# The last expert weighed ahead of its second layer, and two steps in halves, in a fused conv, attention and mixture-of-experts kernel

## The chip, the cores and the metric

The kernel runs on all 8 cores of one Trainium2 chip, one image of the batch on each core, with the same weights. Its time is the device time of the slowest core, in microseconds (us). A core has TensorE (matrix products into PSUM), VectorE, ScalarE and GpSimd (elementwise work), and SyncE, whose queue issues most of the DMAs. Each engine runs its own list of instructions in order; semaphores tie the lists together.

## The reference

Input x is 8 images of 128 channels by 16x16 pixels. All of it is float32. Three layers follow one another, each added to its input:

```
x = x + conv_block(groupnorm(x))            # norm, 1x1 convs, depthwise 3x3, linear attention, silu, 1x1 conv
t = tokens(x)                               # 256 tokens of 128 channels
t = t + attention(layernorm(t))             # 8 heads, local windows of 17 and 16 window tokens
t = t + experts(layernorm(t))

# experts: softmax gate over 8 experts, the two largest kept (comb, zero for the others)
for e in range(8):
    h = gelu(xf @ W1[e] + b1[e])            # 128 -> 512, exact gelu
    y = h @ W2[e] + b2[e]                   # 512 -> 128
    acc = acc + comb[:, e, None] * y
```

Every expert is computed for every token; `comb` is the token's share of expert e, which is zero for most.

## The kernel before, in words

A core holds its image as one tile, 128 channels on the partitions and 256 pixels (tokens) along the row. Nothing is looped over in memory: the kernel is a single pass, written out by hand in one block per engine (`block.sync`, `block.tensor`, `block.scalar`, `block.gpsimd`, `block.vector`), with a `wait_ge` ahead of an instruction wherever another engine has to be done. The order of the lines in a block is the order in which the engine works; there is no planner. PSUM has eight banks, `bank[0]` to `bank[7]`, and `P[i]` is the first 256 columns of bank i. `half(h)` is the slice of 128 columns h.

**Second norm** (lines 534 to 565 of TensorE, 812 to 829 of ScalarE, 1064 to 1074 of VectorE). It normalises X1 = X + conv output over the channels. TensorE makes the centered X1 in `P[3]` as the sum of two products: `center` times X (line 540), issued ahead of the linear attention's product (line 543), and the folded output projection times `silu` (line 548). ScalarE loads its function table for logarithm and exponential after SiLU (line 815), squares `P[3]` (line 818), copies a piece of expert weights (line 775), and, when TensorE has averaged the squares over the channels (line 553), takes logarithm and exponential (lines 753 and 755), which gives the reciprocal root. VectorE multiplies (line 1074), giving `hn`, which the attention's projections read. All of these are whole, 256 columns. The first norm and the third one already work by column halves, with `square_halves` and `rsqrt_halves`; the two halves of their centered input lie in different banks.

**Experts** (lines 655 to 735 of TensorE). For expert e, `hidden(e)` makes the four tiles of the hidden layer in `P[0]` to `P[3]`, each of 128 hidden channels by 256 pixels. A product of full precision is made of three fast passes on values split in a high and a low part (line 658 for the first layer, line 682 for the second). ScalarE applies GELU into `hid` (line 881); VectorE casts and subtracts to get the high and low parts (lines 1184 and 1193). `output(e - 1)` follows `hidden(e)` on TensorE. Expert e's output lies in bank 4 + e % 4. The last expert is different: its second layer reads the unsplit float32 `hid` and weights in full-precision products, two passes each (line 734).

**Weighing.** The gate's shares go out to device memory and come back spread over the partitions as `share` (lines 428 to 431), 256 columns for each expert. `weigh(e)` on VectorE (line 1200) makes `prod_y` = (output + b2) x share; the dictionary `WEIGHED_AFTER` puts the weighing of experts 0 to 5 among the splits of experts 4 to 6. GpSimd adds experts 0 to 5 to X2 (line 992). VectorE weighs and adds the last two (lines 1259 to 1263), and SyncE stores X2 with one DMA (line 435) and waits for it.

Of the kernel before, what the change touches and what calls it, by code (L numbers as in the profile page):

```python
# [18 lines left out]
ALU = mybir.AluOpType  # L19
# [4 lines left out]
C = 128  # L24
# [18 lines left out]
NE = 8  # L43
# [56 lines left out]
def hybrid_kernel(nc, x_d, const_d, rows_d, taps_d, conv_d, attn_d, bv_d, gate_b_d, expert_d, comb_d, out_d):  # L100
    with ExitStack() as ctx:
# [100 lines left out]
        with ExitStack() as convs:  # L202
# [7 lines left out]
        hid_split = [split(f"hid_split{k}", C, FT * PIX) for k in range(2)]  # L210
        prod_y = [sb(f"prod_y{k}", C, PIX) for k in range(Y_BANKS)]
# [15 lines left out]
        centered, sq_ready, var_ready, log_ready, rstd_ready = sems("centered sq_ready var_ready log_ready rstd_ready")  # L227
# [28 lines left out]
            "h_ready gelu_done gelu_hi hid_hi hid_lo y_done weighted added")  # L256
        ROOT, SHIFT_STEP, GATE_STEPS = 4, 6, 16
# [143 lines left out]

        Y_HALVES, VAR_HALVES = (bank[3], bank[2]), (bank[4], bank[5])
# [16 lines left out]
        def _(sp):  # L419
# [14 lines left out]
            sp.wait_ge(added, NE)  # L434
            sp.dma_start(out_d, X2[:, :]).then_inc(stored, 16)
            sp.wait_ge(stored, 16)
# [3 lines left out]
        def _(pe):  # L440
# [99 lines left out]
            mm(P[3], center[:, :], X[:, :], start=True, stop=False)  # L540
            pe.wait_ge(qc_copied, 1)
            pe.wait_ge(ctx_masked, 1)
            mm(P[7], context[:, :], qc[:, :], start=True, stop=True).then_inc(lin_ready, 1)
            pe.wait_ge(const_in, 16)
# [3 lines left out]
            mm(P[3], conv_out_c, silu[:, :], start=False, stop=True).then_inc(centered, 1)  # L548
# [3 lines left out]
            pe.wait_ge(sq_ready, 1)  # L552
            mm(P[1], mean[:, :], sq2[:, :], start=True, stop=True).then_inc(var_ready, 1)  # L553
# [6 lines left out]
            pe.wait_ge(hn_ready, 1)  # L560
# [88 lines left out]
            for h in range(TILES):  # L649
                pe.wait_ge(sq_half, TILES + h + 1)  # L650
                mm(VAR3_HALVES[h][:, 0:C], mean[:, :], sq3[:, half(h)], start=True, stop=True).then_inc(var_half, 1)  # L651
# [79 lines left out]
            pe.wait_ge(weighted, NE - Y_BANKS)  # L731
            for f in range(FT):
                pe.wait_ge(gelu_done, (NE - 1) * FT + f + 1)
                t = mm(P[FT + (NE - 1) % Y_BANKS], tile(raw_weight(NE - 1, 1), f), tile_pixels(hid[(NE - 1) % 2], f),  # L734
                       start=(f == 0), stop=(f == FT - 1))
            t.then_inc(y_done, 1)
# [3 lines left out]
        def _(act):  # L740
# [8 lines left out]

            def rsqrt(k, out, src):  # L750

                act.wait_ge(var_ready, k + 1)
                S(out[:, :], src, ACT.Ln, bias=eps[:, :]).then_inc(log_ready, 1)
# [545 lines left out]
```

## Time and profile before

| What | Value |
|---|---|
| Median of 3 runs | 70.84 us (70.68 to 71.15) |
| Profiled execution, its own time | 70.67 us |
| Its span, slowest core (core 7) | 69.0 us |
| Spans of all cores | 67.0 to 69.0 us |
| TensorE busy (matmul) | 62.2 us, 90% |
| ScalarE busy | 47.0 us, 68% |
| VectorE busy | 44.8 us, 65% |
| GpSimd busy | 38.0 us, 55% |

The span runs from a core's first instruction to its last; the time of a run is 1.67 us more than that in the profiled execution. Busy shares are averages over stages in which different engines set the pace. PE is TensorE, DVE VectorE, ACT ScalarE, POOL GpSimd, SP SyncE. PEld is TensorE's loading of weights, which overlaps its matmuls.

### The profile page before, as it was taken

The page shows a single profiled execution, that of the slowest core. Times are in us where ns is not written, and L with a number is a line of the kernel's source. Part 1 is how long each engine was busy: PE and PEld are TensorE (multiplying, and loading weights), DVE is VectorE, ACT ScalarE, POOL GpSimd, SP SyncE. Part 2 cuts the span into 40 slices and gives each one's busy share as a digit, 9 for nine tenths or more (in the row PEclk, how much of TensorE's full clock was granted, in tenths as well). Part 3 has the DMA queues.
Part 4 walks back from the last instruction along what each step waited for, and adds up shares of the span by engine and source line. Part 5 has one row for each costly group of instructions (what it writes and reads, how often), then busy time and mean ns, then how long its engine had stood idle before and what let it go on. Part 6 is the DMA issues. An engine that isn't in the chain of part 4 may idle for free.

```text
span 69.0 us, 1775 instructions; the slowest of 8 cores (67.0 to 69.0 us)
## 1 busy us (share of the span) xinstructions
PE 62.2 (90%) x643; PEld 56.4 (82%) x643; DVE 44.8 (65%) x123; ACT 47.0 (68%) x116; POOL 38.0 (55%) x56
## 2 busy tenths in 40 slices
PE   3999999999598789999998999999999999999910
PEld 3989997999494678987787779999999989999700
DVE  4733127997692245699796075996794769997550
ACT  2403566798939897889669597789699795955000
POOL 5895800499992479496999910057105217557300
PEclk9999999999999999999999999999999999999996
DMA  0998999999961000000000000000003893000002
GB/s 0 191 247 236 284 285 303 298 313 361 329 258 62 0 0 0 14 0 0 0 10 0 0 0 0 10 0 0 0 5 45 121 339 118 0 0 0 0 0 76
DMA packets 2780, 6.73 MB, mean 98 GB/s; under 512 B 450, under 2 KB 979, under 8 KB 2772
## 3 DMA queue, kind: packets, MB, share of 16 engines
q1 hardware_dynamic: 2336, 6.07, 30.4%
q10 hardware_dynamic: 436, 0.55, 2.7%
q8 instruction: 5, 0.08, 0.5%
q14 instruction: 3, 0.02, 0.1%
HBM read 6.48 MB, written 0.14 MB: 96 GB/s over the span
## 4 chain that ended last, share of the span: by engine, by line
PE 67%; DVE 19%; ACT 7%; issue 2%; DVEq 0%
PE bank L658 17%; PE bank L682 16%; PE bank L457 7%; DVE bank L1039 3%; PE bank L734 3%; ACT L815 2%; PE bank L578 2%; PE bank L589 2%; PE bank L445 2%; DVE outr L1158 2%; PE bank L478 1%; DVE bank L1036 1%; PE bank L483 1%; PE bank L651 1%; PE bank L553 1%
## 5 line engine op out<-in xcount | busy, mean ns | idle before, releaser
L954 POOL TENSOR_TENSOR w_split_lo<-expert,w_split_hi 128x512 fp32r<-128x512 f32 x15 | 18.7, 1272 | 7.9 <-ACT w_split_hi L775 7.5
L881 ACT ACTIVATE hid<-bank,expert 128x256 f32<-128x256 f32 x32 | 13.4, 477 | 3.5 <-PE bank L658 3.5
L1193 DVE TENSOR_TENSOR hid_split_lo<-hid,hid_split_hi 128x512 fp32r<-128x512 f32 (+1 forms) x16 | 10.5, 668 | 0.4 <-ACT hid_split_hi L883 0.2
L658 PE MATMUL bank<-hs_split_hi,w_split_hi 128*128 128x256 f32 x32 | 9.1, 288 | 0.0
L775 ACT ACTIVATE w_split_hi<-expert 128x512 fp32r<-128x512 f32 x15 | 8.9, 624 | 0.0
L658 PE MATMUL bank<-hs_split_hi,w_split_lo 128*128 128x256 f32 x32 | 8.9, 282 | 0.0
L658 PE MATMUL bank<-hs_split_lo,w_split_hi 128*128 128x256 f32 x32 | 8.7, 283 | 0.0
L682 PE MATMUL bank<-hid_split_hi,w_split_hi 128*128 128x256 f32 x28 | 8.1, 290 | 0.1
L992 POOL TENSOR_TENSOR X<-X,prod_y 128x256 f32<-128x256 f32 x6 | 5.2, 861 | 5.4 <-DVE prod_y L1200 5.0
L682 PE MATMUL bank<-hid_split_lo,w_split_hi 128*128 128x256 f32 x28 | 8.1, 290 | 0.0
L682 PE MATMUL bank<-hid_split_hi,w_split_lo 128*128 128x256 f32 x28 | 7.8, 280 | 0.0
L658 PEld LDWEIGHTS bank<-hs_split_hi,w_split_hi 128*128 128x128 f32 x32 | 6.0, 188 | 0.4 <-issue 0.4
L457 PE MATMUL bank<-idle 128*128 128x128 f32 x20 | 5.1, 429 | 1.1 <-DVE idle L998 1.1
L658 PEld LDWEIGHTS bank<-hs_split_hi,w_split_lo 128*128 128x128 f32 x32 | 6.0, 188 | 0.0
L658 PEld LDWEIGHTS bank<-hs_split_lo,w_split_hi 128*128 128x128 f32 x32 | 5.9, 189 | 0.1
L883 ACT ACTIVATE hid_split_hi<-bank,expert 128x256 fp32r<-128x256 f32 x12 | 5.9, 491 | 0.0
L682 PEld LDWEIGHTS bank<-hid_split_hi,w_split_hi 128*128 128x128 f32 x28 | 5.3, 188 | 0.5 <-issue 0.2
L457 PEld LDWEIGHTS bank<-idle 128*128 128x128 f32 x20 | 4.6, 331 | 1.1 <-DVE idle L998 1.1
L682 PEld LDWEIGHTS bank<-hid_split_lo,w_split_hi 128*128 128x128 f32 x28 | 5.3, 188 | 0.2
L1200 DVE SCALAR_TENSOR_TENSOR prod_y<-bank,expert,share 128x256 f32<-128x256 f32 x8 | 3.8, 477 | 2.4 <-DMA share<-comb_rows 0.9
L682 PEld LDWEIGHTS bank<-hid_split_hi,w_split_lo 128*128 128x128 f32 x28 | 5.3, 189 | 0.0
L1184 DVE CAST hid_split_hi<-hid 128x512 fp32r<-128x512 f32 (+1 forms) x10 | 4.3, 432 | 1.3 <-ACT hid L881 1.3
(240 smaller groups left out, 143.9 us busy)
## 6 DMA issues: line engine op xcount, KB each, us to landing
expert<-in_expert SPq DMA_DIRECT2D x8, 514.5 KB, 11.9
share<-comb_rows SPq DMA_DIRECT2D x4, 256.0 KB, 5.6
con<-in_const ACTq DMA_DIRECT2D x1, 398.0 KB, 6.1
attn_w<-in_attn SPq DMA_DIRECT2D x1, 324.0 KB, 6.8
conv_w<-in_conv SPq DMA_DIRECT2D x1, 199.0 KB, 5.4
taps_w<-in_taps ACTq DMA_DIRECT2D x1, 137.0 KB, 3.1
X<-in_x SPq DMA_DIRECT2D x1, 128.0 KB, 2.9
out<-X SPq DMA_DIRECT2D x1, 128.0 KB, 1.7
```

The costliest lines, as they stand in the source:

```text
L457: mm(bank[i][:, 0:C], idle[:, :], idle[:, :], start=True, stop=True)
L658: return mm(P[f], tile(w_split[e][0][a], f), hs_split[b][:, :], start=(a, b) == PASSES[0], stop=(a, b) == PASSES[-1])
L682: t = mm(P[FT + e % Y_BANKS], tile(w_split[e][1][a], f), hid_split[e % 2][b][:, f * PIX:(f + 1) * PIX], start=(f == 0 and (a, b) == PASSES ...
L734: t = mm(P[FT + (NE - 1) % Y_BANKS], tile(raw_weight(NE - 1, 1), f), tile_pixels(hid[(NE - 1) % 2], f), start=(f == 0), stop=(f == FT - 1))
L775: S(w_split[e][layer][0][:, :], raw_weight(e, layer), ACT.Copy).then_inc(w_hi, 1)
L881: S(hid[e % 2][:, pixel], P[f], ACT.Gelu, bias=b1(e, f)).then_inc(gelu_done, 1)
L883: S(hid_split[e % 2][0][:, pixel], P[f], ACT.Gelu, bias=b1(e, f)).then_inc(gelu_hi, 1)
L954: G.tensor_tensor(w_split[e][layer][1][:, :], raw_weight(e, layer), w_split[e][layer][0][:, :].bitcast(F32), ALU.subtract).then_inc(w_read ...
L992: G.tensor_tensor(X2[:, :], X2[:, :], prod_y[e % Y_BANKS][:, :], ALU.add).then_inc(added, 1)
L1184: V.tensor_copy(hid_split[e % 2][0][:, part], hid[e % 2][:, part]).then_inc(hid_hi, 1)
L1193: V.tensor_tensor(low, hid[e % 2][:, part], high.bitcast(F32), ALU.subtract).then_inc(hid_lo, 1)
L1200: V.scalar_tensor_tensor(prod_y[e % Y_BANKS][:, :], P[FT + e % Y_BANKS], b2(e), share[:, e * PIX:(e + 1) * PIX], ALU.add, ALU.mult).then_i ...
```

## The change

1. **Second norm.** The centered X1 comes in two column halves, in banks 3 and 0; half of `center` times X is issued ahead of the linear attention's product and half behind it. Squares, averages (banks 1 and 7), logarithms, exponentials and the multiply are each done by halves, with the helpers of the other two norms. The helper `rsqrt` for whole tiles goes. The weight copy that stood between square and logarithm still does.
2. **Last expert.** Its GELU values are written back to PSUM in place (`P[f]`), with the waits of the earlier experts on `hid` left out. VectorE multiplies each of the four tiles by the expert's share on the way to `hid`. TensorE then makes the second layer in two pixel halves, in banks 4 and 7, all four tiles for the first half, then all four for the second.
3. **Bias of the last expert.** As the share is now applied ahead of the second layer, the term share x b2 is made separately: a scalar multiply on VectorE (`bias_y`) after the weighing of expert 3, and an add to X2 on GpSimd ahead of the add of expert 4.
4. **End.** VectorE multiplies the four tiles, then weighs and adds expert 6, then adds each half of the last output from PSUM to X2. SyncE stores each half when it is done.

```diff
@@ sync
-            sp.wait_ge(added, NE)
-            sp.dma_start(out_d, X2[:, :]).then_inc(stored, 16)
-            sp.wait_ge(stored, 16)
+            for h in range(TILES):
+                sp.wait_ge(summed, h + 1)
+                sp.dma_start(out_d[:, half(h)], X2[:, half(h)]).then_inc(stored, 16)
+            sp.wait_ge(stored, TILES * 16)
@@ tensor
-            mm(P[3], center[:, :], X[:, :], start=True, stop=False)
+            mm(X1_HALVES[0][:, 0:C], center[:, :], X[:, half(0)], start=True, stop=False)
             pe.wait_ge(qc_copied, 1)
             pe.wait_ge(ctx_masked, 1)
             mm(P[7], context[:, :], qc[:, :], start=True, stop=True).then_inc(lin_ready, 1)
+            mm(X1_HALVES[1][:, 0:C], center[:, :], X[:, half(1)], start=True, stop=False)
...
-            mm(P[3], conv_out_c, silu[:, :], start=False, stop=True).then_inc(centered, 1)
+            for h in range(TILES):
+                mm(X1_HALVES[h][:, 0:C], conv_out_c, silu[:, half(h)], start=False, stop=True).then_inc(centered_half, 1)
...
-            pe.wait_ge(sq_ready, 1)
-            mm(P[1], mean[:, :], sq2[:, :], start=True, stop=True).then_inc(var_ready, 1)
+            for h in range(TILES):
+                pe.wait_ge(sq_half, TILES + h + 1)
+                mm(VAR2_HALVES[h][:, 0:C], mean[:, :], sq2[:, half(h)], start=True, stop=True).then_inc(var_half, 1)
...
-            pe.wait_ge(weighted, NE - Y_BANKS)
-            for f in range(FT):
-                pe.wait_ge(gelu_done, (NE - 1) * FT + f + 1)
-                t = mm(P[FT + (NE - 1) % Y_BANKS], tile(raw_weight(NE - 1, 1), f), tile_pixels(hid[(NE - 1) % 2], f),
-                       start=(f == 0), stop=(f == FT - 1))
-            t.then_inc(y_done, 1)
+            pe.wait_ge(weighted, NE - Y_BANKS + 1)
+            for h in range(TILES):
+                for f in range(FT):
+                    pe.wait_ge(hid_shared, f + 1)
+                    t = mm(LAST_HALVES[h][:, 0:C], tile(raw_weight(NE - 1, 1), f), tile_pixels(hid[(NE - 1) % 2], f)[:, half(h)],
+                           start=(f == 0), stop=(f == FT - 1))
+                t.then_inc(last_done, 1)
@@ scalar
-            act.wait_ge(centered, 1)
-            S(sq2[:, :], P[3], ACT.Square).then_inc(sq_ready, 1)
+            square_halves(TILES, sq2, X1_HALVES)
             high_weights(3, 4)
-            rsqrt(0, rstd2, P[1])
+            rsqrt_halves(TILES, rstd2, VAR2_HALVES)
             high_weights(4, 6)
...
-                    if e >= 2:
+                    if 2 <= e < NE - 1:
...
-                    S(hid[e % 2][:, pixel], P[f], ACT.Gelu, bias=b1(e, f)).then_inc(gelu_done, 1)
+                    S(hid[e % 2][:, pixel] if e < NE - 1 else P[f], P[f], ACT.Gelu, bias=b1(e, f)).then_inc(gelu_done, 1)
@@ gpsimd
             for e in range(NE - 2):
+                if e == NE // 2:
+                    pool.wait_ge(bias_shared, 1)
+                    pool.wait_ge(added, e)
+                    G.tensor_tensor(X2[:, :], X2[:, :], bias_y[:, :], ALU.add).then_inc(bias_added, 1)
+                    pool.wait_ge(bias_added, 1)
@@ vector
-            dve.wait_ge(rstd_ready, 1)
-            V.tensor_tensor(hn[:, :], P[3], rstd2[:, :], ALU.mult).then_inc(hn_ready, 1)
+            for h in range(TILES):
+                dve.wait_ge(rstd_half, TILES + h + 1)
+                V.tensor_tensor(hn[:, half(h)], X1_HALVES[h][:, 0:C], rstd2[:, half(h)], ALU.mult).then_inc(hn_ready, 1)
...
                     for done in WEIGHED_AFTER.get((e, i), ()):
                         weigh(done)
-
-            for e in (NE - 2, NE - 1):
-                weigh(e)
-                dve.wait_ge(added, e)
-                dve.wait_ge(weighted, e + 1)
-                V.tensor_tensor(X2[:, :], X2[:, :], prod_y[e % Y_BANKS][:, :], ALU.add).then_inc(added, 1)
+                    if (e, i) == (5, 1):
+                        dve.wait_ge(share_in[NE // 2 - 1], 16)
+                        V.tensor_scalar(bias_y[:, :], share[:, (NE - 1) * PIX:], b2(NE - 1), None, ALU.mult).then_inc(bias_shared, 1)
+
+            for f in range(FT):
+                dve.wait_ge(gelu_done, (NE - 1) * FT + f + 1)
+                V.tensor_tensor(hid[(NE - 1) % 2][:, f * PIX:(f + 1) * PIX], P[f], share[:, (NE - 1) * PIX:], ALU.mult).then_inc(hid_shared, 1)
+            weigh(NE - 2)
+            dve.wait_ge(added, NE - 2)
+            dve.wait_ge(weighted, NE - 1)
+            V.tensor_tensor(X2[:, :], X2[:, :], prod_y[(NE - 2) % Y_BANKS][:, :], ALU.add).then_inc(added, 1)
+            dve.wait_ge(added, NE - 1)
+            for h in range(TILES):
+                dve.wait_ge(last_done, h + 1)
+                V.tensor_tensor(X2[:, half(h)], LAST_HALVES[h][:, 0:C], X2[:, half(h)], ALU.add).then_inc(summed, 1)
```

The banks of the halves are `LAST_HALVES = (bank[4], bank[7])`, `X1_HALVES = (bank[3], bank[0])` and `VAR2_HALVES = (bank[1], bank[7])`. The rest of the diff adds the tile `bias_y` and the semaphores, and shifts the counts of the shared half semaphores for the third norm.

## Rows read from the trace of the kernel before

**Rows 1.** The cores: span, and mean granted TensorE clock.

```profile
core 0: 68.7 us, clock 0.991
core 7: 69.0 us, clock 0.992
```

**Rows 2.** Chain of waits, core 7, in order of time: start, length, engine, line.

```profile
62.39 1.60 PE bank L682 x12
63.99 1.74 PE bank L734 x8
```

**Rows 3.** Timeline of SP, core 7: start, length, engine, line, operation.

```profile
50.88 1.76 SPq L431 DMA_DIRECT2D share<-comb_rows  x4
...
66.86 0.34 SPq L435 DMA_DIRECT2D out<-X  x1
```

**Rows 4.** Timeline, core 7, ahead of the linear attention's product.

```profile
19.48 0.35 DVE L1064 SCALAR_TENSOR_TENSOR context<-bank,krec,con 128x128 f32<-128x128 f32 x1
...
19.94 0.35 PEld L543 LDWEIGHTS bank<-qc,context 128*128 128x128 f32 x2
```

**Rows 5.** Timeline, core 7, second norm.

```profile
22.43 0.38 ACT L818 ACTIVATE sq<-bank 128x256 f32<-128x256 f32 x1
22.71 0.62 ACT L775 ACTIVATE w_split_hi<-expert 128x512 fp32r<-128x512 f32 x1
...
23.60 0.47 ACT L753 ACTIVATE rstd<-bank,eps 128x256 f32<-128x256 f32 x1 [0.27 <-PE bank L553]
...
24.56 0.42 DVE L1074 TENSOR_TENSOR hn<-bank,rstd 128x256 f32<-128x256 f32 x1 [1.68 <-ACT rstd L755]
```

**Rows 6.** Timeline, core 7, third norm, already in halves.

```profile
38.31 0.52 ACT L760 ACTIVATE sq<-bank 128x128 f32<-128x128 f32 x2 [0.44 <-PE bank L647]
...
39.17 0.63 ACT L765 ACTIVATE rstd<-bank,eps 128x128 f32<-128x128 f32 x2 [0.34 <-PE bank L651]
...
40.02 0.49 DVE L1168 TENSOR_TENSOR hs_split_hi<-bank,rstd 128x128 fp32r<-128x128 f32 x2 [2.66 <-ACT rstd L768]
```

**Rows 7.** Timeline, core 7: two VectorE multiplies, PSUM by SBUF, in a row.

```profile
10.59 0.42 DVE L1026 TENSOR_TENSOR q_cols<-bank,rstd 128x256 f32<-128x256 f32 x1 [1.47 <-ACT rstd L768]
10.93 0.42 DVE L1028 TENSOR_TENSOR kpad<-bank,rstd 128x256 f32<-128x256 f32 x1
```

**Rows 8.** The tile `share`, core 7: first weighing (timeline), and DMA landings.

```profile
55.73 0.48 DVE L1200 SCALAR_TENSOR_TENSOR prod_y<-bank,expert,share 128x256 f32<-128x256 f32 x1 [0.91 <-DMA share<-comb_rows]
...
DMA to landing us min/median/max: 4.8/5.6/6.2
```

**Rows 9.** Timelines of core 7 and core 3: the same small scalar multiply.

```profile
20.21 0.90 DVE L1067 TENSOR_SCALAR parbias<-con,conv_w 128x2 f32<-128x2 f32 x1
...
19.30 0.22 DVE L1067 TENSOR_SCALAR parbias<-con,conv_w 128x2 f32<-128x2 f32 x1
```

**Rows 10.** Timelines of VectorE, GpSimd and ScalarE, core 7, expert 6 and after.

```profile
59.80 0.47 DVE L1200 SCALAR_TENSOR_TENSOR prod_y<-bank,expert,share 128x256 f32<-128x256 f32 x1
60.20 0.56 DVE L1184 CAST hid_split_hi<-hid 128x512 fp32r<-128x512 f32 x1
60.80 1.11 DVE L1193 TENSOR_TENSOR hid_split_lo<-hid,hid_split_hi 128x512 fp32r<-128x512 f32 x1
...
62.22 0.68 DVE L1193 TENSOR_TENSOR hid_split_lo<-hid,hid_split_hi 128x512 fp32r<-128x512 f32 x1
62.82 0.47 DVE L1200 SCALAR_TENSOR_TENSOR prod_y<-bank,expert,share 128x256 f32<-128x256 f32 x1
...
59.36 1.11 POOL L992 TENSOR_TENSOR X<-X,prod_y 128x256 f32<-128x256 f32 x1 [1.02 <-DVE prod_y L1200]
...
60.62 0.74 POOL L992 TENSOR_TENSOR X<-X,prod_y 128x256 f32<-128x256 f32 x1
...
61.45 1.57 ACT L881 ACTIVATE hid<-bank,expert 128x256 f32<-128x256 f32 x4 [0.70 <-PE bank L658]
```

**Rows 11.** Timeline of VectorE, core 0: the second subtraction of expert 6.

```profile
61.49 0.68 DVE L1193 TENSOR_TENSOR hid_split_lo<-hid,hid_split_hi 128x512 fp32r<-128x512 f32 x1
```

More of the change, by code:

```diff
@@ L210, in hybrid_kernel @@
         hid_split = [split(f"hid_split{k}", C, FT * PIX) for k in range(2)]
+        bias_y = sb("bias_y", C, PIX)
         prod_y = [sb(f"prod_y{k}", C, PIX) for k in range(Y_BANKS)]
@@ L226, in hybrid_kernel @@
             "stats_done mv_done gmean_ready gspread_done gvar_ready glog_done grstd_ready xn_ready center_scaled")
-        centered, sq_ready, var_ready, log_ready, rstd_ready = sems("centered sq_ready var_ready log_ready rstd_ready")
         centered_half, sq_half, var_half, log_half, rstd_half = sems("centered_half sq_half var_half log_half rstd_half")
@@ L256, in hybrid_kernel @@
             "h_ready gelu_done gelu_hi hid_hi hid_lo y_done weighted added")
+        hid_shared, bias_shared, bias_added, last_done, summed = sems("hid_shared bias_shared bias_added last_done summed")
         ROOT, SHIFT_STEP, GATE_STEPS = 4, 6, 16
@@ L400, in half @@
             return slice(h * C, (h + 1) * C)
+        LAST_HALVES = (bank[4], bank[7])
+        X1_HALVES, VAR2_HALVES = (bank[3], bank[0]), (bank[1], bank[7])
         Y_HALVES, VAR_HALVES = (bank[3], bank[2]), (bank[4], bank[5])
@@ L559, in _ @@
             pe.wait_ge(x1_ready, 1)
-            pe.wait_ge(hn_ready, 1)
+            pe.wait_ge(hn_ready, TILES)
             mm(bank[6][:, 0:NW], q_w, hn[:, 0:NW], start=True, stop=True).then_inc(qw_proj, 1)
@@ L649, in _ @@
             for h in range(TILES):
-                pe.wait_ge(sq_half, TILES + h + 1)
+                pe.wait_ge(sq_half, 2 * TILES + h + 1)
                 mm(VAR3_HALVES[h][:, 0:C], mean[:, :], sq3[:, half(h)], start=True, stop=True).then_inc(var_half, 1)
@@ L748, in _ @@
             act.dma_start(gate_b[:, :], gate_b_d.partition_broadcast(C)).then_inc(gate_b_in, 16)
-            def rsqrt(k, out, src):
-                act.wait_ge(var_ready, k + 1)
-                S(out[:, :], src, ACT.Ln, bias=eps[:, :]).then_inc(log_ready, 1)
-                act.wait_ge(log_ready, k + 1)
-                S(out[:, :], out[:, :], ACT.Exp, scale=-0.5).then_inc(rstd_ready, 1)
             def square_halves(k, out, src):
@@ L815, in _ @@
             nc.scalar.preload_act_table_set("natural_log_exp_and_others")
-            act.wait_ge(centered, 1)
-            S(sq2[:, :], P[3], ACT.Square).then_inc(sq_ready, 1)
+            square_halves(TILES, sq2, X1_HALVES)
             high_weights(3, 4)
-            rsqrt(0, rstd2, P[1])
+            rsqrt_halves(TILES, rstd2, VAR2_HALVES)
             high_weights(4, 6)
-            act.wait_ge(hn_ready, 1)
+            act.wait_ge(hn_ready, TILES)
             act.wait_ge(pad_zeroed, 3)
@@ L867, in _ @@
             high_weights(12, 14)
-            square_halves(TILES, sq3, X2_HALVES)
-            rsqrt_halves(TILES, rstd3, VAR3_HALVES)
+            square_halves(2 * TILES, sq3, X2_HALVES)
+            rsqrt_halves(2 * TILES, rstd3, VAR3_HALVES)
             nc.scalar.preload_act_table_set("gelu_and_others")
@@ L1166, in _ @@
             for h in range(TILES):
-                dve.wait_ge(rstd_half, TILES + h + 1)
+                dve.wait_ge(rstd_half, 2 * TILES + h + 1)
                 V.tensor_tensor(hs_split[0][:, half(h)], X2_HALVES[h][:, 0:C], rstd3[:, half(h)], ALU.mult).then_inc(hs_hi, 1)
```

## The prediction

> **What bounds it now.** I read the cores first. The slowest of this execution is core 7, with core 0 close behind [rows 1]; its granted clock is near full, so the clock explains nothing here. Then the chain of waits, in order of time: the last part is TensorE back to back through the second layer of expert 6 and that of the last expert, which takes 1.74 us [rows 2], then VectorE's weighing of the last expert and an add, then the store. The store is issued at 66.86 and the span ends at 69.0 [rows 1, 3]: 2.14 us follow that no engine's work fills. Two stretches of this chain are what the change touches: the tail from about 60 us, and the second norm at 21 to 25 us, where the chain alternates ScalarE, TensorE and VectorE with nothing beside it that could hide a step. In between the chain is only computation, so what the norm gains should reach the tail.
>
> **Second norm.** (a) TensorE multiplies half of X by `center` ahead of the attention product instead of all of it; the other half goes behind. The product's weights start to load at 19.94, only 0.11 after the `context` it waits for ends (19.48 plus 0.35) [rows 4]. So the wait is VectorE's, and the 0.2 us of TensorE work taken out ahead of it are mostly hidden: I count −0.05 (bounds 0 and −0.22: a pass of 256 columns is 1.74 / 8 = 0.22 [rows 2], and half a product of two passes is as much). What follows on TensorE ends far before ScalarE's table load, which still releases the square.
> (b) The chain from the square's start to the end of `hn` takes 22.43 to 24.98, 2.55 us [rows 5]. The third norm is already in column halves and shows the price: 38.31 to 40.51, 2.20 [rows 6]. But here a weight copy stands between square and logarithm. It starts at 22.71 and occupies ScalarE for about 0.57. Behind two half squares (second one 0.24 after the first, the copy another 0.24 later) it starts at 22.91 and lets the first logarithm begin at 23.48, while the half variance would be there at 22.43 + 0.86 = 23.29, by the third norm. Before, the logarithm began at 23.60: −0.12. From logarithm to end: 1.38 before, 39.17 to 40.51 = 1.34 in halves: −0.04. Bounds: −0.35 if the copy did not get in the way, +0.1 if two more half instructions of ScalarE than can overlap stand on the chain (two squares took 0.52, one whole 0.38: 0.14). I take −0.15, the value that the rows give with the copy.
> Sum of the norm: −0.2, bounds −0.5 and +0.1. The four local-bias products and the mask product stay behind the variance on TensorE and move with it; `hn` now waits for two increments, and everything queued behind (`qw_proj`, the key and query products) waits for the second, which is in the sum.
>
> **The tail.** What it removes: after the last matmul, a weighing (0.47 each [rows 10]) and a whole add, together 1.0 with their waits (65.73 to the issue at 66.86, with 0.1 more for hand-overs), and a store of 1 KB rows. What it adds: four VectorE multiplies of 128x256 from PSUM by the share ahead of the last layer; the bias term, one scalar multiply on VectorE after the weighing of expert 3 and one add on GpSimd; the last add and the store in halves.
> Multiplies of this kind (PSUM by SBUF) follow each other in 0.34 and last 0.42 [rows 7]. VectorE is busy until the weighing of expert 5 starts at 62.82; a weighing gives way 0.40 later (59.80 to 60.20 [rows 10]), so without the bias term the four start at 63.22, 63.56, 63.90 and 64.24, and T, the end of the last, is 64.66. TensorE is free for them from 63.99 [rows 2]: VectorE, not TensorE, is now what the last layer waits for. The last four GELUs are done by 63.02 (61.45 plus 1.57 [rows 10]), early enough. The last layer keeps its columns (8 passes of 256 become 16 of 128, 1.74 us in all); first half: one pass pair after T, second half four pairs of 0.22 more, so it ends near T + 1.30 (0.12 to wake, 0.08 to fill, 0.22, 0.88). Meanwhile VectorE weighs expert 6 and adds it (T − 0.08 to T + 0.92), adds the first half at T + 1.0 and the second at T + 1.38, done T + 1.67. SP issues the first half-store at about T + 1.3; consecutive issues on its queue are 0.44 apart (1.76 for four) [rows 3], so the second goes at T + 1.7. The landing of a half may be shorter. No row shows a store of 64 KB; I take −0.05 against the 2.14, near the one store there is, with bounds of −0.4 and, if the two stores lie in each other's way, +0.4 (one more turn on the queue). The end is then T + 1.65 where it was 66.86.
>
> **What the bias term costs.** It lands where VectorE has no room on core 7. There, the shares came late: the first weighing waited 0.91 for the DMA [rows 8], and since then VectorE runs without a gap. Its own data are no problem: the last share DMA landed 6.2 after an issue at 52.2, so by 58.4, and the bias multiply starts at 60.2. A scalar multiply from SBUF collides with GpSimd: one of 2 elements per partition took 0.90 beside a GpSimd subtraction, and 0.22 on core 3 where none was running [rows 9]. The same with the subtraction at 60.80: 1.11 against 0.68 for the next one, its end 0.55 after the end of GpSimd's add (60.62 plus 0.74) [rows 10]. The Trainium skill, "SBUF — State Buffer", section "Who interferes with whom", makes this a matter of order: whichever of VectorE and GpSimd starts first holds the shared ports for its whole instruction, and the other waits. By that rule the sum hangs on who asks first at each hand-over: −0.25 for the tail if VectorE does at the cast, +0.45 if GpSimd does (rival 3). The trace agrees that one waits for the other's end; the order in the changed kernel no row can show.
> So I step through it. The bias multiply starts at 60.20, is held until GpSimd's add ends near 60.4, costs 0.15 more; the cast then ends near 60.95, GpSimd's next add near 61.5, the first subtraction at 62.05 (61.91 before). The new GpSimd add now falls where GpSimd was idle, 61.95 to 62.6, and holds back the second subtraction: it ends at 63.2 instead of 62.90. Everything from there is 0.3 late: T = 64.96. TensorE's tiles of expert 6 start 0.3 late too, and are still done before they are needed for T. End: 64.96 + 1.65 = 66.61 against 66.86, **−0.25** on core 7. On core 0 VectorE has 0.7 to spare: its second subtraction starts at 61.49 and ends 62.17 [rows 11], which gives T = 64.23 with the same 0.3 (62.17 + 0.3 + 1.76, the distance from 62.90 to 64.66), and an end of 65.88. Its store was issued near 66.56 (68.7 less 2.14): −0.65. Bounds of the bias term: +0 (hidden in other waits) and +1.0 (the multiply's own 0.2 and a whole GpSimd add of 0.74).
> The dropped waits of the last GELUs cost nothing and give nothing: they already waited for TensorE. GELU into PSUM instead of SBUF: no dearer. GpSimd's adds end about 0.35 later, before VectorE's add of expert 6 needs them (T + 0.5). The other bank assignments move no instruction.
>
> **Sum.** Core 7: −0.2 − 0.25 = −0.45. Core 0: −0.2 − 0.65 = −0.85, from 68.7. Core 7 sets the end: the profiled execution's 70.67 becomes 70.2, and since it is 0.17 below the median of the runs (70.84), the median becomes **70.35**.
>
> **Rivals.**
> 1. *The DMA lateness of core 7 is not typical*, or GpSimd yields as it does now; then the gain of core 0 or a little more counts: −0.8 to −1.0, 69.95. For: core 0's VectorE shows no gap from a DMA wait, and has its slack. Against: core 7 is the latest already ahead of the shares. Chance 0.30.
> 2. *The tail gives back everything*: contention costs 0.5 to 0.6 instead of 0.3, or the two half-stores end no earlier than one: total −0.1, 70.75. For: every VectorE subtraction beside GpSimd is held in rows 10. Chance 0.18.
> 3. *Slower*: at the cast of expert 6 GpSimd wins the port each time. The cast waits for its add (to 61.36), the subtraction for the bias add, and ends at 62.9; the second ends at 63.9, T = 65.66, store 0.45 later than before. Less 0.2 from the norm: +0.25, and with a norm that gives nothing +0.45: 71.2. It decides once the second subtraction ends after about 63.65. Against: GpSimd starts its next add 0.15 after the last (60.47 to 60.62), VectorE follows within 0.05. Chance 0.07.
> 4. *It does not do what it says*: the halves add instructions but the chain still waits for the second half each time, and both stretches end where they were: 70.84. Chance 0.05.
> The forecast itself, 70.1 to 70.6, has 0.40.
>
> **Numbers.** Within 1% (0.71 us, about what measurement can tell from no change) is 70.13 to 71.55. Faster: rival 1 (0.30) and a tenth of the rest, 0.38. Slower by more than that needs rival 3 and a bad store together: 0.04. Same: 0.58. The range reaches from rival 1's 69.7 to the doubtful side of rival 2, 71.0.
>
> **What would show it.** Logarithm of the second norm 1.05 after the first square's start and `hn` done 2.4 after it; the attention product at most 0.1 earlier. In the tail: four multiplies 0.34 apart directly behind the weighing of expert 5, TensorE waiting for the last of them; the second subtraction of expert 6 ending 0.3 later relative to TensorE; the last add 0.3 long, 1.4 after T; two store issues 0.44 apart. The prediction is wrong if the subtractions beside the new GpSimd add are not held, if TensorE's last layer in halves takes clearly more than 1.74, or if the second store lands later than 2.2 after its issue.

## The result, and the profile after

The changed kernel takes 70.34 us (median of 20 runs, 69.62 to 71.23); the kernel before, in 20 runs beside it, 70.94. The ratio is 0.9924, 95% interval 0.9901 to 0.9947: 0.5 to 0.6 us faster, clear of noise and below one per cent. Forecast were 70.35, 0.49 below the median shown then (70.84). Ratios in this document leave out executions in which the cores of a chip were in a slower state (two of the 20 here, two of six for `whole`, three of six for `act_bias`); times are medians of all executions.

The cores of the profiled execution, from the view of spans and granted clocks. All are at full clock. Where a mean is lower elsewhere, the dip lies outside the stretch that is compared below: in the kernel before on core 7 the granted clock is 1.00 up to 67.00 us and 0.71 in the last 2 us, behind the last product; on core 7 of norm_only (mean 0.975) it is 0.70 between 7 and 9 us and 1.00 from 20 us on, and that core ends like the others.

```profile
core 0: 67.6 us, clock 1.000
core 1: 68.5 us, clock 1.000
core 7: 68.2 us, clock 1.000
```

Cores start at different moments: the VectorE instruction that makes `context`, which ends just ahead of the changed part, starts between 18.15 and 19.75 before and between 18.36 and 20.27 after, on different cores in each execution. I therefore read every core from there: span less start of `context`, called *context to end* below. It is steadier than the span, and shows what the change does on one core. Spans are known to 0.1 us, so a single value of it can be off by 0.05.

**The second norm**, timeline of core 1 (start, length, engine, line, operation):

```profile
20.27 0.35 DVE L1069 SCALAR_TENSOR_TENSOR context<-bank,krec,con 128x128 f32<-128x128 f32 x1
...
21.48 0.39 ACT L815 ACTIVATE silu<-bank 128x256 f32<-128x256 f32 x1 [0.92 <-PE bank L547]
...
23.17 0.45 ACT L761 ACTIVATE sq<-bank 128x128 f32<-128x128 f32 x2
...
23.50 0.63 ACT L776 ACTIVATE w_split_hi<-expert 128x512 fp32r<-128x512 f32 x1
...
24.03 0.63 ACT L766 ACTIVATE rstd<-bank,eps 128x128 f32<-128x128 f32 x2
...
24.89 0.49 DVE L1080 TENSOR_TENSOR hn<-bank,rstd 128x128 f32<-128x128 f32 x2 [1.24 <-ACT rstd L769]
```

`hn` is done at 25.38, 5.11 after `context`; before it was 24.98 less 19.48, 5.50 [rows 4, 5]. Of these 0.39, `context` to SiLU gives 0.04 (1.21 against 1.25), square to logarithm 0.31 (0.86 against 1.17 in [rows 5]), logarithm to `hn` 0.03. The weight copy starts at 23.50 and the logarithm 0.53 later, with no idle time of ScalarE between them.

**The tail** on core 0, where the shares came in time, VectorE's timeline:

```profile
58.68 0.47 DVE L1206 SCALAR_TENSOR_TENSOR prod_y<-bank,expert,share 128x256 f32<-128x256 f32 x1
59.07 0.44 DVE L1266 TENSOR_SCALAR bias_y<-share,expert 128x256 f32<-128x256 f32 x1
59.44 0.41 DVE L1190 CAST hid_split_hi<-hid 128x512 fp32r<-128x512 f32 x1
59.88 1.11 DVE L1199 TENSOR_TENSOR hid_split_lo<-hid,hid_split_hi 128x512 fp32r<-128x512 f32 x1
60.92 0.47 DVE L1206 SCALAR_TENSOR_TENSOR prod_y<-bank,expert,share 128x256 f32<-128x256 f32 x1
61.31 0.83 DVE L1199 TENSOR_TENSOR hid_split_lo<-hid,hid_split_hi 128x512 fp32r<-128x512 f32 x1
62.07 0.47 DVE L1206 SCALAR_TENSOR_TENSOR prod_y<-bank,expert,share 128x256 f32<-128x256 f32 x1
62.47 1.40 DVE L1270 TENSOR_TENSOR hid<-bank,share 128x256 f32<-128x256 f32 x4
63.79 0.47 DVE L1206 SCALAR_TENSOR_TENSOR prod_y<-bank,expert,share 128x256 f32<-128x256 f32 x1
64.36 0.42 DVE L1274 TENSOR_TENSOR X<-X,prod_y 128x256 f32<-128x256 f32 x1
64.82 0.29 DVE L1278 TENSOR_TENSOR X<-bank,X 128x128 f32<-128x128 f32 x1
65.34 0.29 DVE L1278 TENSOR_TENSOR X<-bank,X 128x128 f32<-128x128 f32 x1 [0.23 <-PE bank L742]
```

GpSimd's add of the bias term, same core:

```profile
60.59 1.01 POOL L992 TENSOR_TENSOR X<-X,bias_y 128x256 f32<-128x256 f32 x1
```

SP's timeline on the same core:

```profile
65.14 0.86 SPq L439 DMA_DIRECT2D out<-X  x2
```

And the last stretch of TensorE in its chain of waits:

```profile
63.23 2.09 PE bank L742 x16
```

The four multiplies stand directly behind the weighing of expert 5 and end at T = 63.87. TensorE could begin at 63.23 and needs 2.09 instead of the 1.74 of [rows 2], as it waits for them. The second store is issued 0.34 before 66.00, at 65.66, and the span ends 1.94 after that; the one whole store took 2.14 [rows 1, 3]. The second subtraction (61.31) lasts 0.83, where it had 0.68 in [rows 10, 11]: it is held by GpSimd's new add, which ends at 61.60; the subtraction ends 0.54 after that. From the first weighing to T VectorE's timeline on this core names no wait.

### The profile page after: what moved, and what is told of

It is laid out like the page before. It is cut to its first block, busy times and chain, and to the rows that moved or that the text cites. A ratio compares the mean times of both kernels' runs of the same rounds, so it can differ in the third digit from the quotient of the medians.

```text
span 68.5 us, 1810 instructions; the slowest of 8 cores (66.2 to 68.5 us)
## 1 busy us (share of the span) xinstructions
PE 63.1 (92%) x657; PEld 57.9 (85%) x657; DVE 46.2 (68%) x129; ACT 47.5 (69%) x119; POOL 39.2 (57%) x57
## 4 chain that ended last, share of the span: by engine, by line
PE 67%; DVE 17%; DMA 5%; ACT 4%; issue 2%; DVEq 0%
PE bank L665 17%; PE bank L689 15%; DMA X<-in_x 5%; DVE bank L1044 3%; PE bank L742 3%; ACT L816 2%; PE bank L461 2%; PE bank L585 2%; PE bank L596 2%; DVE outr L1164 2%; PE bank L449 2%; PE bank L482 1%; PE bank L535 1%; DVE bank L1041 1%; PE bank L491 1%
## 5 line engine op out<-in xcount | busy, mean ns | idle before, releaser
L881 ACT ACTIVATE hid<-bank,expert 128x256 f32<-128x256 f32 x28 | 11.9, 479 | 2.5 <-PE bank L665 2.4
L497 PEld LDWEIGHTS bank<-q_diag,q_cols 128*128 128x128 f32 x36 | 4.3, 195 | 0.1
```

The lines of the kernel that those rows point to most:

```text
L497: t = mm(bank[i][:, n * C:(n + 1) * C], token_tile(cols, side, y, n), tile(diag, side * SIDES + y), start=(side == 0 and y == 0 and n == 0 ...
L881: S(hid[e % 2][:, pixel] if e < NE - 1 else P[f], P[f], ACT.Gelu, bias=b1(e, f)).then_inc(gelu_done, 1)
```

## The experiments

All ratios are of the time to the kernel before on the same chip, with 95% intervals of ±0.2 to ±0.7%. That is not enough to order kernels that differ by 0.3 us, and not every pair of kernels ran on one chip, so verdicts rest on context to end, which each profile gives eight times. "In time" is a core on which the timeline names no wait of the first weighing for the shares; idle times of 0.15 us and less are not named there. With each wait stands that core's context to end; where several cores waited, their number is given.

| Kernel | Ratio (interval) | Shares in time: context to end | Wait of the first weighing for shares: context to end |
|---|---|---|---|
| before | 1 | 48.80 to 49.03 (7 cores) | 0.91: 49.52 |
| changed, first 20 runs | 0.9924 (0.9901 to 0.9947) | 47.84 to 48.05 (5) | 0.25: 48.23; 0.71: 48.57; 0.96: 48.88 |
| changed, again | 0.9875 (0.9831 to 0.9919) | 47.82 to 48.02 (4) | 0.46: 48.37; 0.53: 48.47; 1.10: 49.07; 1.14: 49.17 |
| norm_only | 0.9902 (0.9867 to 0.9938) | 48.36 to 48.48 (5) | 0.17: 48.45; 0.56: 48.70; 0.68: 48.85 |
| tail_only | 0.9911 (0.9875 to 0.9946) | 48.16, 48.24 (2) | 0.45: 48.72 up to 0.99: 49.41 (6) |
| no_bias | 0.9804 (0.9767 to 0.9841) | 47.54 to 47.59 (4) | 0.34: 47.90 up to 0.86: 48.43 (4) |
| whole | 0.9822 (0.9769 to 0.9874) | 47.89 to 48.00 (3) | 0.29: 48.22 up to 0.89: 48.86 (5) |
| early_before | 1.0016 (0.9982 to 1.0049) | 48.86 to 49.02 (8) | none |
| early_after | 0.9843 (0.9796 to 0.9889) | 47.82 to 47.98 (8) | none |
| act_bias | 0.9808 (0.9733 to 0.9882) | 47.62 to 47.94 (5) | 0.28: 48.05 up to 0.76: 48.44 (3) |
| whole_act | 0.9897 (0.9863 to 0.9931) | 47.81 to 47.88 (4) | 0.25: 48.00 up to 1.14: 48.97 (4) |
| defer | 0.9831 (0.9793 to 0.9868) | 47.79 to 47.92 (7) | 0.35: 48.30 |
| defer_act | 0.9855 (0.9803 to 0.9908) | 47.60 to 47.88 (6) | see below: 48.33, 48.40 |
| defer_act_late | 0.9828 (0.9772 to 0.9884) | 47.90, 47.97 (2) | 0.25: 48.09 up to 0.57: 48.39 (6) |

### The two parts alone

**norm_only**: the tail of the kernel before, the new second norm.

> The kernel before with the second norm in column halves; the tail is the old one. Read each core from the start of the VectorE instruction that makes `context`: before, hn is done 5.50 later and the span ends 48.85 later on a core whose shares come in time. Theory (the norm's gain is 0.39 and is carried to the end): hn at 5.11, end at 48.46 on such a core, time -0.4 us against before (ratio about 0.9945). Rival 1 (the prediction's size): hn at 5.3, end 48.65, time -0.2 us. Rival 2 (what the norm gains is lost on the way, as the shares land at a time of their own): hn at 5.11 but end at 48.85 and ratio 1.000.

**tail_only**: the other way round.

> The kernel before with the new tail alone (last expert, bias term, adds and store in halves); the second norm is the old one. It uses semaphores of earlier stages in place of new ones. Theory (the two parts add): context to end 48.85 - 0.59 = 48.26 on a core whose shares come in time, 49.0 to 49.3 on a core whose first weighing waits 0.9 us for them (before: 49.52), time between -0.2 and -0.5 us. Rival (the tail only pays because of the norm's earlier hn): no change of context to end on undisturbed cores, ratio 1.000. Rival 2 (contention eats the tail's gain): VectorE's second subtraction of expert 6 ends 0.4 us later than before relative to TensorE and the end stands at 48.8.

Core 7 of norm_only, from the view of the cores and from VectorE's timeline:

```profile
core 7: 67.9 us, clock 0.975
```

```profile
19.46 0.35 DVE L1062 SCALAR_TENSOR_TENSOR context<-bank,krec,con 128x128 f32<-128x128 f32 x1
```

Core 3 of tail_only in the same two views:

```profile
core 3: 66.7 us, clock 0.999
```

```profile
18.54 0.35 DVE L1073 SCALAR_TENSOR_TENSOR context<-bank,krec,con 128x128 f32<-128x128 f32 x1
```

That is 48.44 and 48.16. On cores in time the norm gives 0.4 and reaches the end in full; the tail gives 0.65 (48.20 from 48.85), both together 0.98. They nearly add; the prediction's size of the norm and the theory that its gain is lost both fall. In time each part alone gained more than expected (0.68 and 0.58 us), as much as both together in the first 20 runs (ratios 0.990, 0.991 and 0.992, on different chips). On a core 0.98 is gained; the kernel showed 0.6. Some 0.4 was missing in that comparison. When the changed kernel was run again its ratio was 0.9875, about 0.9 us, so how much goes missing in the time is itself not settled (0.4 in one comparison, about 0.1 in the other).

### Where the 0.4 went: late shares

In the changed kernel three of eight cores waited at the first weighing. Core 7 of the changed kernel, VectorE's timeline:

```profile
53.55 0.69 DVE L1199 TENSOR_TENSOR hid_split_lo<-hid,hid_split_hi 128x512 fp32r<-128x512 f32 x1
55.20 0.48 DVE L1206 SCALAR_TENSOR_TENSOR prod_y<-bank,expert,share 128x256 f32<-128x256 f32 x1 [0.96 <-DMA share<-comb_rows]
```

To test it, both kernels were run with shares that cannot be late (they hold wrong values then; the tile `share` is also declared earlier, which the cut does not show):

```diff
+            for k in range(NE // 2):
+                sp.dma_start(share[:, 2 * k * PIX:2 * (k + 1) * PIX],
+                             attn_d.rearrange("c k -> (c k)")[512 * k:512 * (k + 1)].partition_broadcast(C)).then_inc(share_in[k], 16)
             sp.wait_ge(combT_copied, 1)
             sp.dma_start(comb_d.rearrange("e (t k) -> (e t) k", k=C), combT[:, :]).then_inc(comb_out, 16)
             sp.wait_ge(comb_out, 16)
-            for k in range(NE // 2):
...
```

> The kernel before with the shares read early: the four broadcasts into `share` are issued right behind the expert weights and read attention weights instead of the gate's shares (so the weighing uses wrong shares; same sizes, same engines). No weighing waits for a DMA then. Theory (lateness of the shares on single cores is part of the time, because the time is that of the slowest core): context to end 48.85 on all 8 cores, time below the kernel before by 0.1 to 0.3 us. Rival (the slowest core is the one that starts late, the shares are irrelevant): same time as before.

> The changed kernel with the shares read early in the same way. Theory (the change gains 0.98 us on a core whose shares come in time, and part of it is lost in the kernel's time since late shares now cost their full wait): context to end 47.86 on all 8 cores, and against early_before, on the same chip, -0.9 to -1.0 us (ratio between the two 0.986). Rival (the missing 0.4 us has to do with cores that start late or with noise of the slowest core, not with shares): -0.55 us between the two, as between after and before.

The cores of early_after:

```profile
core 0: 66.4 us, clock 0.999
core 1: 67.7 us, clock 0.999
core 2: 67.6 us, clock 1.000
core 3: 67.3 us, clock 1.000
core 4: 67.3 us, clock 0.975
core 5: 67.2 us, clock 0.975
core 6: 67.3 us, clock 0.999
core 7: 67.3 us, clock 0.998
```

Context to end is 47.8 to 48.0 on all eight, and the time is 69.63 against 70.85 for early_before on the same chip: −1.2 us (ratio of the two 0.983, with the two intervals some ±0.006). So the full gain of a core comes out when no share is late: the ratio 0.983 is clear of the 0.9924 of the first 20 runs, though not of the 0.9875 of the changed kernel run again. The expectation for early_before fell in its time: the old kernel gains nothing from shares in time (1.0016), though its one late core had ended 0.67 later. The table shows why the changed kernel is the more sensitive. With a wait of 0.91 the old kernel's core ended 0.67 later, and in norm_only waits of 0.56 and 0.68 cost 0.25 and 0.41: some 0.3 is absorbed, as TensorE is the bound there and VectorE has room. In the changed kernel waits of 0.25, 0.71 and 0.96 cost 0.37, 0.71 and 1.02: nothing is absorbed, since from the first weighing to T VectorE has no gap left. T, the end of the last multiply, comes 9.22 to 9.25 us after the start of the first weighing on all eight cores of the changed kernel, late or not, and on all eight of tail_only, early_after and the changed kernel again. In the kernel before the way from that start to the end of the span is 13.42 to 13.70 us on six cores, 13.27 on the one that waited, and 13.33 on core 3, whose first weighing started 0.4 later than on most though its timeline names no wait. What is shown is the price of lateness on a core; that it makes up the whole missing 0.4 of the time is argued from it.

### What the bias term costs

**no_bias**: the multiply into `bias_y` and the GpSimd add left out.

> The changed kernel without the last expert's bias term: neither the VectorE multiply into bias_y nor the GpSimd add of it (its output lacks share x b2 of expert 7). Theory (the bias term delays T, the end of the last multiply, by 0.38 us, 0.35 of it the multiply itself, and the end follows T): T at 43.76 after context instead of 44.14, span end 47.5 instead of 47.86, time -0.35 us against the changed kernel (ratio to before 0.987). Rival (TensorE is about to be the bound behind VectorE): T moves by 0.38 but the end only by 0.1, ratio 0.991. On a core whose shares are 0.9 late both give at least -0.35.

Core 0, VectorE's timeline (second subtraction, a weighing, the multiplies, the last half):

```profile
60.80 0.68 DVE L1194 TENSOR_TENSOR hid_split_lo<-hid,hid_split_hi 128x512 fp32r<-128x512 f32 x1
61.40 0.47 DVE L1201 SCALAR_TENSOR_TENSOR prod_y<-bank,expert,share 128x256 f32<-128x256 f32 x1
61.80 1.40 DVE L1263 TENSOR_TENSOR hid<-bank,share 128x256 f32<-128x256 f32 x4
...
64.75 0.29 DVE L1271 TENSOR_TENSOR X<-bank,X 128x128 f32<-128x128 f32 x1 [0.30 <-PE bank L742]
```

TensorE's last layer in the chain of waits of that core:

```profile
62.92 1.80 PE bank L742 x16
```

The subtraction is back at 0.68. T is 43.74 after `context` (63.20 less 19.46) instead of 44.14; the end moves by 0.32, from 47.87 to 47.55. The rival of 0.1 falls, but TensorE's 1.80 is next to its 1.74 without a gap: a little more and TensorE is the bound. The time fell with it (ratio 0.9804, where 0.987 was expected).

**act_bias**: the multiply on ScalarE instead.

```diff
+                    if (e, f) == (5, FT - 1):
+                        act.wait_ge(share_in[NE // 2 - 1], 16)
+                        S(bias_y[:, :], share[:, (NE - 1) * PIX:], ACT.Copy, scale=b2(NE - 1)).then_inc(bias_shared, 1)
```

> The changed kernel with the bias multiply (share x b2) moved from VectorE to ScalarE, behind the last GELU of expert 5, where ScalarE idles 0.7 us before the next expert; the GpSimd add stays. Theory (of the 0.38 us that the bias term costs on T, 0.35 is the multiply on VectorE): T at 43.78 after context on an undisturbed core, end at 47.5, time -0.3 us against the changed kernel. Rival (the GpSimd add is what holds VectorE, and it now falls on the first subtraction of expert 6 too): T stays at 44.1 and the end at 47.85.

T is at 43.9 on three of the five cores in time and their end at 47.62 to 47.64: 0.25 gained, not 0.35. On a fourth the first weighing started 0.14 later (end 47.77). On the fifth, core 4, it started 0.15 later and ScalarE itself waited for the last share, which puts T another 0.15 back, and the end is 47.94; its timeline:

```profile
57.95 0.51 ACT L886 ACTIVATE bias_y<-share,expert 128x256 f32<-128x256 f32 x1 [0.76 <-DMA share<-comb_rows]
```

The difference of T to no_bias, 0.15, is what the GpSimd add alone costs: the second subtraction ends at 42.18 after `context`, against 42.02 without the add and 42.41 with the multiply on VectorE too. So of the bias term's 0.39, 0.23 is the multiply and 0.16 the add that holds the subtraction.

### Do the halves pay?

**whole**: last layer, last add and store whole, the rest as changed.

> The changed kernel with the last expert's second layer whole again (one product of 256 columns for each of the four tiles, into one bank), one add of it, and one store; multiplies by the share and bias term as in the change. Theory (behind T VectorE's chain of weighing and adding expert 6 is the longer one, so halves of the last layer gain nothing, and they put half of TensorE's work, 0.9 us, behind T): last add starts at T + 1.0 and is whole, 0.42; store issued at T + 1.46 instead of the second half's T + 1.79; span end -0.3 us against the changed kernel on every core, ratio to before about 0.988. Rival (halves pay, by an earlier first store and a smaller last one): the end comes 0.1 to 0.3 us later than in the changed kernel, ratio to before 0.994 to 0.996.

Core 5, VectorE's last two rows in the timeline:

```profile
62.79 0.42 DVE L1271 TENSOR_TENSOR X<-X,prod_y 128x256 f32<-128x256 f32 x1
63.52 0.42 DVE L1274 TENSOR_TENSOR X<-bank,X 128x256 f32<-128x256 f32 x1 [0.31 <-PE bank L740]
```

TensorE's last layer in the chain:

```profile
61.67 1.76 PE bank L740 x8
```

My theory fell. T is 62.30 here (60.90 plus the 1.40 of four multiplies), and TensorE is not held by it: tile by tile it needs each product only 0.44 after the last, while VectorE delivers one every 0.34. It runs 1.76 without a gap, and the last add waits for TensorE, not for VectorE's own chain. In halves TensorE asks for all four tiles within 0.9 us, and waits; what that costs, the shorter last add (0.29) and the shorter way from the store's issue to the end (1.94 against 2.12) give back. Context to end 47.89 and 47.87 (core 0 of the changed kernel): on cores in time the halves of the last layer neither cost nor give anything that this measure shows. The time went further, to a ratio of 0.9822 where the theory asked for 0.988; the medians of all executions give 0.988, and the difference to the changed kernel is not explained by these profiles. **whole_act** asks the same with the multiply on ScalarE:

> act_bias with the last layer, the last add and the store whole. Theory (with the last layer whole TensorE runs without a gap behind expert 6 and is the bound, T no longer is): context to end 47.9 on an undisturbed core, as with the whole layer alone, but a core whose shares are 0.9 late gains the full 0.35 us: 48.5 instead of 48.86. Rival (T sets the end there as well): 47.55 on an undisturbed core.

47.81 to 47.88 on cores in time: T went 0.2 earlier, the end did not move, as the theory has it with TensorE the bound. Two cores with waits of 0.25 and 0.26 ended at 48.00 and 47.96, where `whole` with 0.29 ended at 48.22: there the 0.2 of T reaches the end. The two latest cores miss the 48.5, as their waits were 1.10 and 1.14 (48.99, 48.97; the changed kernel again, same waits: 49.07 and 49.17). They gain 0.1 to 0.2, not 0.35; on both ScalarE had waited as well, 1.36 and 1.10 for the last share, with the GELUs of expert 6 behind it.

### A version that bears late shares

**after_again** and **defer** on one chip:

```diff
-            WEIGHED_AFTER = {(4, 0): (0,), (4, 1): (1,), (5, 0): (2,), (5, 1): (3,), (6, 0): (4,), (6, 1): (5,)}
+            WEIGHED_AFTER = {(4, 1): (0, 1), (5, 0): (2,), (5, 1): (3,), (6, 0): (4,), (6, 1): (5,)}
```

> The changed kernel once more, to stand beside the two below on one chip. Every theory: ratio to before 0.992 as in its first 20 runs; context to end 47.86 on cores whose shares come in time, and one for one more with the wait of the first weighing.

> The changed kernel with one entry moved: the weighing of expert 0 stands behind the second subtraction of expert 4 instead of between the two. Theory (VectorE waits 0.2 to 1.0 us for late shares at that point with a subtraction ready behind it, and the changed kernel pays this wait in full): the subtraction (0.60 between starts) fills the wait, so waits of up to 0.6 vanish and one of 0.96 becomes 0.4; cores in time stay at 47.86; late cores at most 48.3; time -0.3 to -0.5 us against the changed kernel. Rival (the wait only moves, as the second subtraction waits for ScalarE's last GELU of expert 4 there): undisturbed cores 0.2 later, late ones unchanged, ratio the same or worse.

Core 7 of defer, the only one with a wait (VectorE's timeline):

```profile
53.76 1.36 DVE L1199 TENSOR_TENSOR hid_split_lo<-hid,hid_split_hi 128x512 fp32r<-128x512 f32 x2
55.47 0.87 DVE L1206 SCALAR_TENSOR_TENSOR prod_y<-bank,expert,share 128x256 f32<-128x256 f32 x2 [0.35 <-DMA share<-comb_rows]
```

Both subtractions run ahead of the wait. The share was 0.35 late for a weighing that stands 0.63 later (35.52 after `context` instead of 34.89), so it would have been some 1.0 in the changed kernel, and this core ends at 48.30, not 48.9 (an estimate from the 48.88 of a wait of 0.96). Cores in time pay nothing (47.79 to 47.92). The time is 69.68 against 70.06 for the changed kernel beside it; the intervals (0.9793 to 0.9868 and 0.9831 to 0.9919) overlap. This execution of defer had one late core and that of the changed kernel four, which is chance and not the edit; what the edit does is shown by core 7.

**defer_act**: defer and act_bias together.

> defer together with act_bias (bias multiply on ScalarE). Theory (the two gains are of different kinds and add): cores in time at 47.6 as in act_bias, late cores below 48.1, time -0.6 to -0.8 us against the changed kernel, ratio to before about 0.982. Rival (act_bias already took what lateness could cost): same as act_bias, -0.3 us.

Six cores end at 47.60 to 47.88, as in act_bias; two at 48.33 and 48.40 with no wait at all on VectorE's weighings. ScalarE's timeline on one of them, core 0:

```profile
58.85 0.51 ACT L886 ACTIVATE bias_y<-share,expert 128x256 f32<-128x256 f32 x1 [1.33 <-DMA share<-comb_rows]
59.27 1.19 ACT L881 ACTIVATE hid<-bank,expert 128x256 f32<-128x256 f32 x3
```

The multiply needs the last of the four share DMAs, and the GELUs of expert 6 queue behind it. The time is 69.99, 0.07 below the changed kernel beside it where 0.6 to 0.8 was expected, and above defer's 69.68: the two gains do not add. The last run moved the multiply one expert on (its expectation names the GELUs of expert 5 as the ones that queued; they are those of expert 6):

> defer_act with the bias multiply on ScalarE one expert later, behind the last GELU of expert 6. In defer_act two of eight cores lost 0.75 us, since ScalarE waited 1.3 us there for the last of the four share DMAs with the GELUs of expert 5 queued behind. Theory (that wait is the whole loss, and ScalarE's gap of 0.45 before the last GELUs takes the 0.42 of the multiply): no core waits for a share on ScalarE; T at 43.9 to 44.0 and context to end 47.65 to 47.75 on all cores but those whose shares are more than 0.6 late; time at or below defer's, ratio to before 0.980. Rival (the multiply in the shorter gap pushes the last GELUs or GpSimd's add of it into VectorE's second subtraction): T at 44.1 or later and the end at 47.85, as in defer, ratio 0.983.

ScalarE's timeline on core 0 of it:

```profile
60.66 0.54 ACT L886 ACTIVATE bias_y<-share,expert 128x256 f32<-128x256 f32 x1
61.26 1.54 ACT L881 ACTIVATE bank<-bank,expert 128x256 f32<-128x256 f32 x4
```

ScalarE no longer waits for a DMA, but in time the rival was right: the end stands at 47.9 on the two cores in time, as in defer, with the last GELUs directly behind the multiply. VectorE's second subtraction takes 0.92 to 0.95 on all cores instead of 0.83, and T comes 8.5 after the first weighing, against 8.6 in defer and 8.4 in defer_act: half of the multiply's 0.2 is gained. In this execution six cores had late shares, and none ended above 48.39. Its ratio, 0.9828, is that of defer (0.9831). Defer, one entry in a table, is the version that I would keep; it is ahead of the changed kernel by 0.4 us in the medians and not clear of noise.

## Why the prediction was right or wrong

The time was right to 0.01 us, and part of that is luck. The gain was forecast as 0.49 and measured as 0.54 (by the ratio) to 0.60; the level agrees to 0.01 because the kernel before was 0.10 slower in the 20 runs than in the three that were shown. The sum itself, with core 7's −0.45, gives 70.39, rounded to 70.35. Its one large error is the norm, taken 0.2 us too small. The tail is right within 0.05 on both kinds of core, as its small errors cancel. What the sum held of late shares (−0.25 for core 7 instead of −0.65) was the right price for a late core, taken for a wrong reason.

- *Attention product, −0.05*: right (0.04). The weights' load was already held by `context`.
- *Square to logarithm, −0.12*: too small, it is −0.31. I let the copy start 0.48 behind the square's start and hold ScalarE for 0.57. The rows show starts 0.33 and 0.53: two half squares take 0.45 here, not the 0.52 of [rows 6]. The logarithm then begins 0.86 behind the square, exactly as in the third norm, which has no copy there. It starts as soon as the copy lets it, so the copy may still be what it follows, but it costs nothing against the third norm. The bound of −0.35 for that case was the truth, and the value that I took in its place was 0.2 too small. *Logarithm to `hn`, −0.04*: 0.03.
- *The multiplies*: right; 0.34 apart (1.40 for four), directly behind the weighing of expert 5, TensorE waiting for the last one.
- *Second half done at T + 1.67*: 1.76 (65.63 less 63.87), *second store at T + 1.7*: 1.79. *Landing −0.05*: too small, 0.2 shorter from issue to end (1.90 to 1.98 over the eight cores, before 2.09 to 2.24). Together the end equals T + 1.59 of the old count, against T + 1.65.
- *Bias term, first subtraction 0.14 later and second 0.3*: measured from the weighing of expert 3 on core 7, 0.19 and 0.34, by the same mechanism and in the order that I took (VectorE's cast before GpSimd's add); rival 3 did not occur on any core, as T keeps its distance of 9.22 to 9.25 from the first weighing. One reading behind it was wrong: on core 3 GpSimd did run subtractions beside the small multiply of [rows 9]. Its timeline there:

```profile
18.18 2.50 POOL L954 TENSOR_TENSOR w_split_lo<-expert,w_split_hi 128x512 fp32r<-128x512 f32 x2
```

  The multiply (19.30 to 19.52) fell where one of the two ended (19.45) and the other began (19.40), so its 0.22 shows a short wait and not the absence of one; the 0.90 of core 7 ends with GpSimd's subtraction, 21.11 against 21.08. The collision stands, by this and by the subtractions. The Trainium skill's rule ("SBUF — State Buffer", "Who interferes with whom") fits: the second subtraction takes 0.83 beside GpSimd's bias add and 0.68 in no_bias, where no such add is.
- *Core 7's tail, −0.25*: there it held, as core 7's wait was nearly the same (0.91, 0.96): 49.52 to 48.88 is −0.64, of which 0.39 is the norm. *Core 0's, −0.65*: right on cores in time (tail_only 0.65; T there at 44.46 and 44.48 after `context`, forecast 64.23 less 19.75, 44.48).
- *Which core sets the end*: this is the step whose reasoning failed. I took the late share for a mark of core 7 and asked only whether it would recur. That core 7 was the latest already ahead of the shares is not so: `context` started there at 19.48 and on core 0 at 19.75, and without its wait core 7's first weighing would have started at 54.82, core 0's did at 55.00. Late shares fall on other cores in each execution, on one to six of eight. What matters is the price: the old kernel absorbs 0.25 to 0.3 of it, the changed one nothing. So a late core gains 0.64 and one in time 0.98; the kernel's 0.6 in the first 20 runs is what a late core gains, and its 0.9 when run again is nearer to one in time. Rival 1 assumed the gain of core 0 for the kernel (69.95) and is what early_after shows (69.63, against 70.85 for its own kernel before). I said of the bias term that VectorE has no room left on core 7, but not that the four multiplies take the last room on every core.

## What to carry to other kernels

When work moves from behind the bottleneck engine to ahead of it, as a share applied before a product, the engine that does it may lose its last gap; ask then for every DMA that this engine waits for what its lateness costs, since before part of it was absorbed. With eight cores and the time of the slowest, look at all of them from a common event inside the program, not at the slowest one's span: here it showed differences of 0.1 to 0.2 us, where the interval of the time from 20 runs was 0.33 us wide. And place a wait for a transfer behind all work that is ready and doesn't need it, as defer does, also on the engine to which a step is moved.

## What the runs showed of the hardware

- The same four DMAs of 256 KB landed in time on one core and 1.1 us late on another in one execution, and the late cores changed between executions (one of eight before, six in tail_only; the 1.1 is a core of the changed kernel run again). What makes them late was not tried.
- Two stores of 64 KB issued 0.52 apart did not get in each other's way: from the issue of the second to the end of the span 1.90 to 1.98 passed on the eight cores of the changed kernel, against 2.09 to 2.24 for the whole one of 128 KB in the kernel before.
- ScalarE starts the next instruction before the last has ended: in the second norm of the changed kernel two half squares occupy 0.45, yet the copy behind them starts 0.33 after the first; the copy lasts 0.63 and lets the next start after 0.53. Sums of durations overstate a chain of short steps.
